# Loading the odd tiles' fields as 120 rows and 8 rows

## The diff under test

The loads of the odd tiles (buffer 1) become two transfers on the same queue, rows 0 to 119 and rows 120 to 127, each of which raises the buffer's semaphore by 16. Those who wait for buffer 1 count 32 a load in place of 16. The even tiles' loads stay as they are.

```diff
+FIFTEEN = 120
...
+        X_DONE = [16, 32]
...
                 if last:
-                    act.sem_inc(x_in[1 - odd], 16)
+                    act.sem_inc(x_in[1 - odd], X_DONE[1 - odd])
                 else:
                     act.wait_ge(drained, SLOTS + t * NSTEP)
-                    nc.scalar.dma_start(x_sb[:, 1 - odd, :], x_rows[bass.ds((t + 1) * P, P), :]
-                                        ).then_inc(x_in[1 - odd], 16)
+                    if odd:
+                        nc.scalar.dma_start(x_sb[:, 0, :], x_rows[bass.ds((t + 1) * P, P), :]).then_inc(x_in[0], 16)
+                    else:
+                        nc.scalar.dma_start(x_sb[0:FIFTEEN, 1, :], x_rows[bass.ds((t + 1) * P, FIFTEEN), :]
+                                            ).then_inc(x_in[1], 16)
+                        nc.scalar.dma_start(x_sb[FIFTEEN:P, 1, :],
+                                            x_rows[bass.ds((t + 1) * P + FIFTEEN, P - FIFTEEN), :]).then_inc(x_in[1], 16)
...
-                            pe.wait_ge(x_in[1 - odd], 16 * (turn + odd + 1))
+                            pe.wait_ge(x_in[1 - odd], X_DONE[1 - odd] * (turn + odd + 1))
...
-                dve.wait_ge(x_in[odd], 16 * (turn + 1))
+                dve.wait_ge(x_in[odd], X_DONE[odd] * (turn + 1))
```

## The computation

```python
def _L0_rec_ref(x, W):
    PAIRS = np.array(list(itertools.combinations(range(32), 2)))
    IDX_I = jnp.asarray(PAIRS[:, 0])
    IDX_J = jnp.asarray(PAIRS[:, 1])
    xi = x[:, IDX_I]
    xj = x[:, IDX_J]
    out = jnp.einsum('bpe,pfe->bpf', xi, W) * xj
    return out
```

## Baseline

| what | value |
|---|---|
| time, median of 3 runs | 686.93 us (686.72 to 687.01) |
| the profiled execution's own time | 686.68 us |
| its span | 684.6 us |
| TensorE matmul busy | 591.9 us (86%) |
| VectorE busy | 591.7 us (86%) |
| ScalarE busy | 41.1 us (6%) |
| HBM read and written | 25.17 MB and 260.05 MB |
| mean rate over the span | 417 GB/s |
| chain that ended last, share of DMA | 63% |

### Profiler output for the unedited kernel

The page is one execution under the profiler, slowest core; times in us unless marked ns, Lnnn a source line. Parts: engine busy times, 40 slices in busy tenths (PEclk is TensorE's granted clock), DMA queues, the critical chain, the costliest instruction groups (busy, mean ns, idle before and its releaser), DMA issues.

```text
span 684.6 us, 8644 instructions
## 1 busy us (share of the span) xinstructions
PE 591.9 (86%) x2800; PEld 255.4 (37%) x2800; DVE 591.7 (86%) x880; ACT 41.1 (6%) x69; POOL 0.7 (0%) x6
## 2 busy tenths in 40 slices
PE   6988979889799897998889988888979989799970
PEld 3352423434243343433444333342433434344330
DVE  3989979889799798998879988998979989799980
ACT  2010100001000010100001000010100101000010
POOL 0000000000000000000000000000000000000000
PEclk9999999999999999999989999999999999999995
DMA  8999999999999999999999999999999999999994
GB/s 364 419 428 428 432 430 435 422 435 425 425 436 421 431 430 421 434 419 435 428 389 431 412 435 413 436 431 421 437 406 397 430 429 416 417 404 422 429 430 183
DMA packets 17429, 285.29 MB, mean 417 GB/s; under 512 B 1936, under 2 KB 1936, under 8 KB 2832
## 3 DMA queue, kind: packets, MB, share of 16 engines
q1 hardware_dynamic: 15264, 269.49, 92.8%
q10 hardware_dynamic: 2160, 15.73, 5.4%
HBM read 25.17 MB, written 260.05 MB: 417 GB/s over the span
## 4 chain that ended last, share of the span: by engine, by line
DMA 63%; DVE 13%; issue 11%; PE 9%; DVEq 0%; SPq 0%
DMA out<-staging 62%; DVE staging L262 11%; PE products L218 9%; DVE staging L264 2%; PE turned L187 1%; DMA x_sb<-x 1%; DVEq L249 0%; SPq L141 0%; DVEq L93 0%
## 5 line engine op out<-in xcount | busy, mean ns | idle before, releaser
L262 DVE TENSOR_TENSOR staging<-products,x_sb 128x768 f32<-128x768 f32 (+6 forms) x624 | 573.3, 967 | 73.5 <-DMA out<-staging 48.9
L218 PE MATMUL products<-w_sb,left 64*128 64x384 f32 (+5 forms) x2528 | 555.2, 549 | 66.0 <-DVE staging L262 54.8
L218 PEld LDWEIGHTS products<-w_sb,left 64*128 64x128 f32 x2528 | 225.6, 192 | 365.8 <-DVE staging L262 232.1
L160 ACT COPY left<-turned 128x512 f32<-128x512 f32 x68 | 39.8, 585 | 619.3 <-PE turned L187 619.3
L264 DVE TENSOR_TENSOR staging<-products,x_sb 128x64 f32<-128x64 f32 x256 | 52.8, 211 | 0.0
L187 PE MATMUL turned<-ident,x_sb 128*128 128x128 f32 x272 | 45.8, 295 | 5.9 <-DMA x_sb<-x 5.9
L187 PEld LDWEIGHTS turned<-ident,x_sb 128*128 128x128 f32 x272 | 29.9, 145 | 42.3 <-issue 42.0
L160 ACT ACT_TABLE_LOAD x1 | 1.3, 1283 | 0.8 <-PEq L293 0.8
L153 POOL TENSOR_SCALAR_AFFINE_SELECT ident<-ident 128x128 f32<-128x128 f32 x1 | 0.3, 292 | 0.1
L151 POOL MEMSET ident<- 128x128 f32 x1 | 0.2, 204 | 0.3 <-POOLq L293 0.3
L293 POOL MEMSET const-bfloat16-1.0<- 128x1 bf16 x1 | 0.1, 102 | 0.0
## 6 DMA issues: line engine op xcount, KB each, us to landing
out<-staging SPq DMA_DIRECT2D x16, 3520.0 KB, 18.7
out<-staging SPq DMA_DIRECT2D x16, 3008.0 KB, 18.4
out<-staging SPq DMA_DIRECT2D x16, 2784.0 KB, 20.6
out<-staging SPq DMA_DIRECT2D x16, 2496.0 KB, 19.6
out<-staging SPq DMA_DIRECT2D x16, 2112.0 KB, 20.4
out<-staging SPq DMA_DIRECT2D x16, 1952.0 KB, 20.4
x_sb<-x ACTq DMA_DIRECT2D x15, 1024.0 KB, 13.1
w_sb<-w SPq DMA_DIRECT2D x2, 1152.0 KB, 20.9
```

Of the source, the lines that this page charges most:

```text
L160: nc.scalar.copy(left[odd][:, b * BATCH:(b + 1) * BATCH, :].rearrange("p m b -> p (m b)"), turned[b % 2][:, :]).then_inc(left_set, 1)
L218: done = nc.tensor.matmul(products[slot][:, half, at * E:(at + size) * E], left[odd][rows, m, :], w_sb[rows, col:col + size * E], start=Tr ...
L262: done = nc.vector.tensor_tensor(dst, products[slot][:, :, at * E:(at + n) * E], right, ALU.mult)
```

## Expected

The prediction took DMA transfers, paced by one lagging engine, to bound the kernel. Relieving it would gain between 9 and 19.6 us, about 10.5 us, giving 676.5 us, range 665 to 689.5 us.

## Measured

The kernel now needs 0.98% more time.

The changed kernel takes 693.37 us (median of 4 runs, 693.32 to 694.07) against 686.83 us before; the ratio is 1.0098, with a 95% interval of 1.008 to 1.0115. It is 6.5 us slower. The profiled execution took 694.07 us (span 692.1 us), 0.7 us more than the median; before it took 686.68 us (span 684.6 us).

A forecast was written before the change was run, and what follows sets the result against it.

The forecast's parts named there:

- The transfers set the pace, and one engine is about 9 us behind the rest.: From 60 us on: DMA share 0.99 to 1.01 at 416 to 431 GB/s; the tail puts some engine about 9 us behind.
- 120 rows go to 15 engines and 8 rows to 8.: Split odd loads: 120 rows go 8 each to 15 engines, the other 8 singly to 8 engines, leaving one engine nothing.
- The relieved engine is the laggard.: Odd loads: the engine left without rows saves 2.45 us per load, 19.6 us in all; if it lags, the kernel gains.
- the whole gain of 10.5 us: Whole kernel: gain between the tail's 9 us and 19.6 us, cut short where the next slowest engine takes over.
- engines 7 and 15 are usually slower: DMA engines: cited from the Trainium skill as usually slower; the prediction noted that no row shows which engine lags.
- If the laggard is one of the eight, the kernel pays 2.4 us.: Rival, odd loads: eight engines take 8 KB more, 0.31 us per load, giving 689.3 us; chance of slower 0.26.
- The second issue costs little.: Odd loads: the second issue costs ScalarE little, and the load's 13.1 us have room in a tile of 41 us.
- What was left out: the start.: Start of the kernel, first odd load beside the matrices' loads: the prediction has no term for it.

## Review

### Why the prediction was wrong

The forecast was 676.5 us, and the kernel took 693.37 us, 6.5 us more than before. There are two causes. The first odd load, split by rows, slowed the transfers at the start: with only that load split the kernel took 690.65 us, 3.8 us over the kernel before. And in each later odd load the engine that already landed its stores last got a row more: with only the seven later loads split the kernel took 689.72 us, 2.9 us over it. Together they make 6.7 us.

The prediction's steps one by one:

- *The transfers set the pace, and one engine is about 9 us behind the rest.* Right. The times at which the last store's semaphore is raised in the kernel before show it: 15 raises at 675.01 to 675.17 us, one at 684.19 us.
- *120 rows go to 15 engines and 8 rows to 8.* Right: the load queue has 7 packets more for each split load (135 + 16 in place of 144). The Trainium skill's "DMA: Bandwidth & Descriptors", section "Why a DMA increments its semaphore by 16 and not by 1", states it as the largest number up to 16 that divides the rows, and that the lowest-numbered engines are taken; the counts here agree with the number, and no record here names an engine.
- *The relieved engine is the laggard.* This is the step that failed. It was a condition from which the whole gain of 10.5 us hung, and no row bore it out. In the changed kernel one engine, read as the relieved one, lands the first store 2.2 us ahead of the others, and one still lands the last store 9.0 us behind. The laggard is among those that take a row more. Every store waits for its slowest engine, and VectorE waits for the stores' places, so that engine's work sets the time of a pair of tiles, which has one odd load: 82.71 us before, 83.11 us with the seven later loads split. With every odd load split into 120, 4 and 4 rows the pair takes 82.81 us, so the laggard goes without the extra row there; split into 120, 7 and 1 rows it takes 83.11 us. The 0.30 us between these two is about the 309 ns of one row.
- *By the Trainium skill's "DMA: Bandwidth & Descriptors" (table row "DMA engines 7/15"), engines 7 and 15 are usually slower.* The same row calls its best guess at the cause SWDGE-specific, which is the path of transfers issued from GpSimd; here SyncE and ScalarE issue all loads and stores, so the row was weak support from the outset. The measurements do not agree here, and they decide, if the lowest-numbered engines are taken: 120 rows then leave out engine 15 and 7 rows leave out engine 7, and the cost stayed in both cases (83.11 us for a pair of tiles). The laggard would then be one of engines 4 to 6. Why it is slower than the others stays open.
- *If the laggard is one of the eight, the kernel pays 2.4 us.* This rival was right, and well sized for its part: the seven later loads cost 2.9 us, 0.40 us in each pair of tiles where 0.31 us was reckoned.
- *The second issue costs little.* Right: with every odd load split into 112 and 16 rows, which fits 8 rows to each engine, the pair takes 82.83 us, 0.12 us over that of before. This is about the rest of the 0.40 us.
- *What was left out: the start.* The prediction put it at nothing. The rival looked at the bytes of each engine alone and so came to 689.3 us. The first odd load runs together with the matrices' loads. Split by rows, it slows them all: from 10 to 25 us the rate was 315 GB/s in place of 424 at the same DMA share, that load's row packets took 503 ns on average in place of 311, and those of one matrix chunk (736 KB) 383 ns in place of 227. Every kernel whose first odd load was split by rows shows it: 302 GB/s with 120, 4 and 4 rows, 326 with 120, 7 and 1, 318 with the first load alone split, 358 with 112 and 16 rows. Split by columns, two transfers as well, it was 407 GB/s. What was lost at the start was not made up: with only the first load split, the kernel was 3.9 us late at 212.93 us and 3.8 us late at the end.

Why a split by rows slows the start is argued, not shown. By the Trainium skill's "DMA: Bandwidth & Descriptors", section "The descriptor swizzle", in a load to 128 partitions each engine writes rows behind one port of SBUF only. If other row counts deal the rows out otherwise, two engines would meet at one port. What the runs show fits this: a split by columns, two transfers of 128 rows, costs little (407 GB/s), a split by rows costs more even with 16 engines at work (358 GB/s). It also fits that in the odd loads between 90 and 530 us, when the other queue stores and so reads SBUF, the row packets of the changed kernel took 309 to 312 ns on average again. In its last odd load it was 339 ns (309 before), which this reading does not explain. No trace names the engine or the port of a packet, and no run took one row to another engine and left the rest as it was, so other readings aren't ruled out.

### What to carry to other kernels

A transfer is over when its slowest engine is, so a backlog in the tail can tell that one engine lags, but not which; before work is taken from one engine, find out by a run whether it is the one that lags. Here another was relieved, and the lagging one got a share of its rows. A row more for the laggard was paid about in full, 0.30 us of the 82.7 us that a pair of tiles takes. Keep a load that shares its time with other loads in the shape of 128 rows, and if it has to be cut, try columns first: here columns left 407 of 424 GB/s at the start, rows 302 to 358.

### What was not expected of the hardware

One of 16 DMA engines, with the same number of rows as the rest, fell behind in the kernel before, from 1.8 us after the others' median at the first store (33 us) to 8 us at 355 us and 9 us at the end. It did so steadily for a while: 2.15 us at 113 us, 4.25 us at 194 us and 6.32 us at 275 us, about 2.1 us in each pair of tiles, which is the time of about seven row packets of 309 ns. That it is the same engine throughout is inferred, as the raises bear no engine's name. And the busy share hid a loss of over a quarter of the rate: it read 1.02 from 10 to 25 us at 424 GB/s as at 302 GB/s (with the odd loads split into 120, 4 and 4 rows). The share says that its packets are in service, not that they move at full speed.
